# Layer norm of the node tiles: the sum of squares taken by ScalarE, group by group

### What is the reference?

```python
def _layernorm(x, axis=-1, eps=1e-05):
    m = jnp.mean(x, axis=axis, keepdims=True)
    v = jnp.var(x, axis=axis, keepdims=True)
    return (x - m) / jnp.sqrt(v + eps)
...
    h = jnp.maximum(_layernorm(x, axis=-1), 0.0)
    x = x + _L0_gnn_ref(h, edge_index, L0_gnn_W3, L0_gnn_b3, L0_gnn_W4, L0_gnn_b4)
    h = jnp.maximum(_layernorm(x, axis=-1), 0.0)
    x = x + _L1_gnn_ref(h, src, dst, edge_weight, L1_gnn_t)
...
```

### What was edited?

For each node tile and layer norm, ScalarE now issues eight activations, one for each group of 64 columns, and each writes the sum of its squares into one column of the variance tile. VectorE's reductions of the squares go, and with them the semaphore between the two. The activation that takes the root waits for the last of the eight.

```diff
             def squares(self, act, m, k, i):
                 if exists(self.n, m, k):
                     act.wait_ge(self.centred[i], 2 * m + k + 1)
-                    ln_square(act, self.XC[i][:, :], self.SQ[i][:, :]).then_inc(self.squared[i], 1)
+                    for g in range(GC):
+                        ins = act.activation(r3(self.SQ[i], GC)[:, g, :], r3(self.XC[i], GC)[:, g, :], ACT.Square, accum_out=self.v_[i][:, g:g + 1])
+                    ins.then_inc(self.var_r[i], 1)
...
-            def variances(self, dve, m, k):
-
-                for i, at in ((0, k), (1, k - 2)):
-                    if exists(self.n, m, at):
-                        dve.wait_ge(self.squared[i], 2 * m + at + 1)
-                        ln_var(dve, r3(self.SQ[i], GC), self.v_[i][:, :]).then_inc(self.var_r[i], 1)
...
-                        nodes.variances(dve, m, k)
```

More of the change, by code:

```diff
@@ L577, in __init__ @@
                 self.x_in, self.xb_in, self.o_stored = (sems(nm + x) for x in ("x_in", "xb_in", "o_stored"))
-                self.centred, self.squared, self.var_r, self.std_r = (sems(nm + x) for x in ("centred", "squared", "var", "std"))
+                self.centred, self.var_r, self.std_r = (sems(nm + x) for x in ("centred", "var", "std"))
                 self.h_r, self.hT_mm, self.hT_r, self.z_mm, self.z_r, self.q_mm, self.x1_r, self.c0_r, self.o_r = (sem(nm + x) for x in (
```

### What did one profiled run look like?

One profiled execution on the slowest core, in us unless ns is written; L12 is line 12 of the kernel. 1 busy time (PEld: TensorE's weight loads), 2 busy tenths in 40 slices (PEclk: granted clock), 3 DMA queues, 4 the chain that ended last, 5 costly groups with the idle time before them and its releaser, 6 DMA issues. The chain is left out here.

```text
span 4421.0 us, 50150 instructions
## 1 busy us (share of the span) xinstructions
PE 2752.4 (62%) x9651; PEld 1813.4 (41%) x9651; DVE 2948.0 (67%) x6748; ACT 987.6 (22%) x2638; POOL 3252.0 (74%) x2545
## 2 busy tenths in 40 slices
PE   5744888888886667674688887331277730355554
PEld 3322555555554445453455555331144420122222
DVE  8983788778787999996799998221267630344443
ACT  0001222222222333332344443000011100122221
POOL 5777888888885777773788886777356668778887
PEclk9975888788886555555555555555555555555555
DMA  8211222222223555555444443111134422111111
GB/s 218 51 35 40 62 60 59 62 59 59 62 64 101 134 134 134 133 134 87 104 113 115 115 114 96 15 16 14 9 107 114 115 63 18 36 41 41 41 41 33
DMA packets 549661, 336.85 MB, mean 76 GB/s; under 512 B 374171, under 2 KB 490924, under 8 KB 549367
## 3 DMA queue, kind: packets, MB, share of 16 engines
q1 hardware_dynamic: 301735, 230.68, 18.6%
q0 software_dynamic: 141504, 63.14, 10.6%
q10 hardware_dynamic: 106382, 42.64, 4.1%
HBM read 188.78 MB, written 152.51 MB: 77 GB/s over the span
## 5 line engine op out<-in xcount | busy, mean ns | idle before, releaser
L727 POOL DMA_INDIRECT out_rows<-l_o,l_ixe x400 | 485.5, 1214 | 229.2 <-issue 229.2
L831 PE MATMUL banks<-place,sort_hiT 125*125 125x400 f32 x800 | 426.1, 667 | 33.4 <-DVE sort_hiT L783 29.9
L2320 PE MATMUL banks<-ident,l_h 125*64 125x125 f32 x400 | 92.4, 412 | 452.5 <-DVE l_h L231 452.5
L706 PEld LDWEIGHTS banks<-w_sb,n_z 128*125 128x125 f32 x1600 | 315.9, 305 | 137.9 <-issue 124.9
L720 POOL DMA_INDIRECT c_g<-qs_dst_by_edge,c_ixj x200 | 273.4, 1367 | 115.4 <-issue 107.5
L714 POOL DMA_INDIRECT t_g<-h_by_edge,t_ix x200 | 251.9, 1259 | 125.3 <-ACT t_ix L1491 75.3
L706 PE MATMUL banks<-w_sb,n_z 128*125 128x64 f32 x1600 | 333.9, 395 | 0.0
L370 POOL DMA_INDIRECT xq<-in_x,src_i x200 | 251.1, 1255 | 99.2 <-issue 99.2
L1121 POOL DMA_INDIRECT sorted_edges<-rec,c_ixp x200 | 261.4, 1307 | 67.5 <-issue 60.4
L714 POOL DMA_INDIRECT c_words<-node_words,c_ixd x200 | 265.3, 1327 | 61.0 <-issue 61.0
L714 POOL DMA_INDIRECT c_x<-in_x,c_ixd x200 | 260.4, 1302 | 66.1 <-issue 61.7
(11 more groups left out here) (394 smaller groups left out, 7335.9 us busy)
## 6 DMA issues: line engine op xcount, KB each, us to landing
n_x<-in_x SPq DMA_DIRECT2D x100, 224.0 KB
n_xb<-in_x SPq DMA_DIRECT2D x100, 224.0 KB
out_rows<-n_o SPq DMA_DIRECT2D x100, 224.0 KB
terms<-zeros ACTq DMA_DIRECT2D x3, 5943.4 KB
sort_src<-in_src_pad SPq DMA_DIRECT2D x50, 244.1 KB
sort_hi<-hi_by_edge SPq DMA_DIRECT2D x50, 244.1 KB
out_rows<-l_o,l_ixe POOLq DMA_INDIRECT x400, 2.8
terms<-t_tr SPq DMA_DIRECT2D x50, 127.0 KB
```

Of the source, the lines that this page charges most:

```text
L706: ins = pe.matmul(bank[7][0:P, (h * U + u) * C:(h * U + u + 1) * C], self.Z[h][:, tile_at(u)], w4_sb[:, :], start=False, stop=h * U + u == ...
L727: pool.indirect_dma_start(out=table, out_offset=bass.IndirectOffsetOnAxis(ap=ix[:, u:u + 1], axis=0), in_=rows_sb[:, u * f:(u + 1) * f], i ...
L831: ins = pe.matmul(self.sel[0:P, a, 0:HALF], lane(self.hiT[b][:, :], i), place[:, a * HALF:(a + 1) * HALF], start=True, stop=True)
L2320: ins = pe.transpose(lane(bank[4 * a + i][0:C, 0:CE], u), rU(H[a])[:, i * U + u, :], ident[0:P, 0:P])
```

### How long did it take before?

| | |
|---|---|
| time, median of 3 | 4426.77 us (4425.11 to 4432.02) |
| profiled execution | 4422.68 us, span 4421.0 us |
| VectorE busy | 2948.0 us, 67% |
| ScalarE busy | 987.6 us, 22% |
| GpSimd busy | 3252.0 us, 74% |
| TensorE busy | 2752.4 us, 62% |
| c2, 1700 to 2040 us: VectorE, ScalarE, GpSimd | 312.28, 119.70, 260.38 us |
| t1, 2420 to 2755 us: VectorE, ScalarE, GpSimd | 315.56, 140.79, 254.80 us |

### What happened to the run time?

New time over old: 1.0213, so slower.

The changed kernel takes 4521.59 us (4517.64 to 4524.21, four runs), against 4426.99 us (4425.11 to 4432.02, four runs) before: a ratio of 1.0213, 95% interval 1.0199 to 1.0228, so 2.1% or 95 us slower. The forecast was 4580 us, in a range of 4490 to 4690.

The account below looks back on a forecast made before the run. The order of ScalarE's program in c2 was taken as decisive: root 3.4 us later, less 0.3, is 3.1 us a turn, 155 over 50 turns; t1 adds 0. 4427 + 155 gives about 4582 us; likeliest 4580, range 4490 to 4690.

Parts of the forecast that it names:

- The edge rows' root stands behind the squarings: First stage (c2): the root VectorE needs before its next scan waits behind both squarings, ending at 1715.7 instead of 1712.28, 3.4 us later.
- 0.36 us from one piece to the next: ScalarE, first stage: assumed step between short activations with sums, 5.8 us for 16, from a 226 ns copy of 64 columns.
- side remark for 0.25 us: Alternative piece size in the forecast: at 0.25 us a piece the kernel would take 4500 us.
- The removed reductions free about 0.3 us a turn in the first stage: VectorE, c2: of 1.25 us removed a turn, about 0.3 comes free, since product c_y waits for TensorE's transposed sums.
- Nothing won or lost in the second stage: Second stage (t1): 0 us, because GpSimd's eight calls of about 1.5 us fill a turn of 12.5 us by themselves.
- check on ScalarE's chain: Second stage (t1): 5.8 us of squares, a root and 5.9 us back to centring, about 12.1 us, fit a 12.5 us turn.

### Why the direction was right and both sizes were off

The main cause of the 95 us lies in the first of the two stages. There ScalarE takes the root that VectorE waits for behind both squarings, and sixteen pieces with sums take longer than two wide squarings: 65 us. The second is that GpSimd's gather calls in the second stage got longer when VectorE's reductions went away: 31 us.

**The edge rows' root stands behind the squarings: right.** The forecast said that the root which VectorE needs before its next scan would be held up by sixteen pieces in the first stage. After the change VectorE waits 96 us for this root in place of 21. With the root moved between the two series, and nothing else changed, the kernel took 4452.3 us in place of 4521.6, and the wait was 25.5 us.

**0.36 us from one piece to the next: the step that was mis-sized.** It was built from a copy of 64 columns (226 ns) with an unpriced amount for reading the sum. The pieces come at 0.24 us: 3.84 us for the sixteen, not 5.8. The read is an instruction of its own, 187 ns long in the profile, but it overlaps with its neighbours, and adds only 0.08 us: without the sums the same pieces came at 0.157 us, and the kernel took 4436.4 us. So the root started 1.46 us later, not 3.4, and the turn of the first stage grew by 1.32 us, not 3.1: 65 us in place of 155. With 0.24 us put into its own sum the forecast would have had 1.16 us a turn, 58 us: the mechanism is right, the size of a piece was the error. (The forecast's side remark for 0.25 us, 4500 us, is a slip in the same sum, which gives 4493.)

**The removed reductions free about 0.3 us a turn in the first stage: right that it is little, still too high.** VectorE's freed 1.25 us turned into a wait of 1.21 us for the transposed sums. From the scan's end to the product that needs them it was 1.67 us before and 1.52 us after, so 0.15 us came free. With the reductions left out and the wide squaring kept, this stage was 5 us shorter, 0.1 us a turn.

**Nothing won or lost in the second stage: wrong.** The forecast took GpSimd's eight calls of 1.5 us as a floor that the change could not move. They do fill the turn, but their length is not fixed. (Its check on ScalarE's chain in this stage used 5.9 us back to the next centring, for which it showed no row; that the chain fits is borne out below, where all pieces stay and the stage is back at 621 us.) The gather calls went from 1.26 to 1.42 us on the mean, and the stage from 617 to 648 us. Leaving out the reductions alone, with the wide squaring kept, gave the same loss (650 us), so ScalarE's pieces did not cause it. Putting two reductions back behind the scan, as load that nobody reads, brought the stage to 621 us and the kernel from 4521.6 to 4502.2 us. Putting the same two elsewhere in the turn left the stage at 662 us and the kernel at 4536.5 us. So VectorE's load does not decide it; which operations run beside the gather calls does. Counted from the timelines (2280 to 2720 us), calls that start 0.4 to 0.6 us behind the scan's start took 1.22 us on the mean where reductions follow the scan (9 calls before the change, 9 with the reductions put back). Where an addition of two SBUF tiles follows it they took 2.16 us (12 calls after the change) and 2.08 us (9 calls with the two reductions elsewhere).

These longest calls are only a part of the loss. Over the whole stage after the change, and against the 1.21 us of an undisturbed call, 19 calls that start within 1 us of the scan's start (2.15 us on the mean) make up 18 us. The 23 that start 1 to 1.4 us behind it (1.46 us) make up 6 us, and the 49 that start about 3 us behind it (1.44 us) another 11 us. Calls that start there before the change took 1.22, 1.37 (a single one) and 1.21 us. The reductions hold back all of VectorE's operations behind them by about 1.2 us, and so the whole pattern shifts against the calls.

A possible mechanism is contention for SBUF between the two engines. The Trainium skill, page "SBUF — State Buffer", section "Who interferes with whom", says that a VectorE instruction with two SBUF inputs contends with a GpSimd instruction that reads SBUF, and that tensor_reduce never contends on trn2. By that rule the runs agree in direction: 1.22 us beside reductions against 2.16 us where the addition follows. But the addition lasts 0.40 us and the call is 0.94 us longer, so it cannot be the addition's length alone; the call also runs beside the centring behind it, which has two SBUF inputs too. Nor does such an operation always lengthen a call. In this turn of the kernel before, a call runs beside two of them and takes 1.21 us:

```profile
2503.95 1.21 POOL L714 DMA_INDIRECT t_g<-h_by_edge,t_ix  x1 [0.30 <-ACT t_ix L1491]
...
2504.11 0.42 DVE L218 SCALAR_TENSOR_TENSOR bs_xc<-bs_sum,bs_y 125x256 f32<-125x256 f32 x1
...
2504.45 0.20 DVE L230 RECIPROCAL n_rstd<-n_std 125x8 f32<-125x8 f32 x1
...
2504.68 0.69 DVE L231 SCALAR_TENSOR_TENSOR n_h<-n_xc,n_rstd 125x512 f32<-125x512 f32 x1
```

So the moment within the call matters as well. That a port is what the calls wait for was not tested, and which part of a call waits no trace shows.

**The two errors partly cancelled:** 90 us too much in the first stage and 31 too little in the second leave the forecast 58 us above the measured time. That it lay this near is in part luck: with the piece at its measured 0.24 us and nothing for the second stage, the same sum gives 4485 us, 37 too low. With both causes taken away, and all of ScalarE's extra work kept, the kernel took 4428.9 us against 4428.1 for the kernel before. So ScalarE's extra work costs nothing measurable in itself. Nothing was won either: the first stage took 671 us in place of 677, and the second, in which VectorE again had two reductions to do, 620 in place of 617. The 7 us that the profiled execution lost ahead of the first stage stood in every other variant too (4 to 12 us), also in the one that was as fast as the kernel before; their cause stays open.

### What carries over to other kernels?

Before work is moved to an engine with a small share of busy time, look in that engine's program for what stands behind it: a short instruction that another engine is waiting for inherits the whole extra length, and moving that one instruction gave back 69 of 95 us here. Ask of the relieved engine what it will wait for next; 1.25 us freed came back as a wait of 1.21 us. And where GpSimd's indirect DMA calls bound a stage, as in the second one here, look at their length: it changed with what VectorE ran beside them (1.26 to 1.42 us on the mean), and taking reductions off VectorE made the stage 31 us longer.

### What did the runs show of the hardware?

- An ACTIVATE of 125x64 fp32 takes 0.24 us and, in a row of sixteen without sums, starts 0.157 us after the one before it; with a sum written out it is two instructions, the second 0.187 us, and one piece then starts 0.24 us after the last. Eight pieces with their sums take 1.92 us where one activation of 512 columns takes 0.63.
- A gather call of GpSimd took 1.21 to 2.17 us in the same stage of one kernel, and the length changed with what VectorE ran beside it. The longest calls (2.17 us after the change) began during the scan and ran on over the addition, the sum and the centring behind it; with reductions behind the scan a call that began at the same point took 1.22 us.
- TensorE's granted clock in t1 was 0.50, the lower level (1.2 GHz), in the kernel before and in the changed one (2340 to 2640 us), so it has no part in the difference. In c2 the mean over 1500 to 2000 us, a mixture of the two levels, was 0.54 in both.
